# Second matrices of two experts indexed from fp32, in a kernel whose second half is reordered

### What is the reference?

```python
def attn(x):                                   # 16 heads of 128
    q, k, v = proj(Wq, bq), proj(Wk, bk), proj(Wv, bv)
    q, k = rotary(q), rotary(k)
    a = softmax(einsum('bhqd,bhkd->bhqk', q, k) * 128 ** -0.5)
    return einsum('bsd,ed->bse', einsum('bhqk,bhkd->bhqd', a, v), Wo) + bo

def ffn(x):                                    # 8 experts, FFN = 1024
    r = sigmoid(x @ Wg.T)
    i = top_k(r + bias, 2)
    w = r[i] / r[i].sum()
    for e in the two experts of a token:
        out += (silu(x @ W1[e].T) * (x @ W3[e].T) * w[e]) @ W2[e].T

x = layernorm(x + attn(x))
x = layernorm(x + ffn(x))
```

### What does the change do?

`CV_LIST` leaves out the W2 chunks of experts 1 and 6, so 64 conversions are left, four or five per head. W2 of a block is then fetched by two pairs of indexed DMAs: `pool_w2f` from the fp32 input, in bounds only for experts 1 and 6, and `pool_w2b` from the bf16 copy, in bounds only for experts 2 to 5, which waits until the first pair has landed. Fourteen more small VectorE steps compute their indices and the new order.

The second half is ordered anew. The transposes of a tile follow the next tile's projection, its router product comes one half tile later still, and ScalarE copies both halves of the transposed tile, except the last. There are three `ybuf` instead of four. The routing no longer waits for the stores of the tiles. The first two blocks both use set `a`, and the first loads of expert 7 are spread over the first blocks.

```diff
-DS_OH, DS_ONP, DS_END = 15, 43, 58
+DS_OH, DS_ONP, DS_END = 15, 47, 72
 NSEQ = 23
+SEQ_SET = [0, 0] + [(n + 1) % 2 for n in range(2, NSEQ)]
+SEQ_IDX = [SEQ_SET[:n].count(SEQ_SET[n]) for n in range(NSEQ)]
...
-    s_we = nc.dram_tensor("we_bf", [6 * 128, MLP * 2], BF16, kind="Internal").ap()
+    s_we = nc.dram_tensor("we_bf", [6 * 128, 2 * 16384], BF16, kind="Internal").ap()
+    s_w2 = nc.dram_tensor("w2_bf", [4 * 128, 16384], BF16, kind="Internal").ap()
...
+    w2ix = nc.alloc_sbuf_tensor("w2ix", [128, 2 * NSEQ], U32)
...
-    ybuf = [at(f"ybuf{i}", kb * K, D, F32) for i, kb in enumerate((168, 176, 152, 160))]
+    ybuf = [at(f"ybuf{i}", (160 + 8 * i) * K, D, F32) for i in range(3)]
...
-    onp = at("onp", 160 * K, 16 * 128, BF16)
-    rhd = at("rhd", 164 * K, 16 * 5 * NSEQ, BF16)
-    jcm = at("jcm", 164 * K, 64 * 7, F32)
...
-    CV_ORDER = (1, 6, 2, 5, 3, 4)
+    CV_LIST = [(e, i) for e in (1, 6, 2, 5, 3, 4) for i in range(8 if e in (1, 6) else 12)]
...
-    def pe_router(t, tt):
+    def pe_xT(t, tt):
         t.wait_ge(sem.dve_x1, tt + 1)
...
         else:
-            t.wait_ge(sem.act_xT, tt)
-            t.wait_ge(sem.dve_xT, tt)
+            t.wait_ge(sem.act_xT, 2 * tt)
         for dc in range(NDC):
             ins = t.transpose(tbank(6 + dc // 8)[:, (dc % 8) * 128:(dc % 8) * 128 + 128],
                               A(x1b[tt % 2], dc * 128, 128), id_bf.ap())
             if dc % 8 == 7:
                 ins.then_inc(sem.pe_xT, 1)
+
+    def pe_router(t, tt):
         for dc in range(NDC):
-            if dc == 0:
-                t.wait_ge(sem.act_xT, tt + 1)
-            elif dc == 8:
-                t.wait_ge(sem.dve_xT, tt + 1)
+            if dc % 8 == 0:
...
             ins = pe_mm(t, bank(4)[:, tt * 8:tt * 8 + 8], A(x1T, dc * 128, 128),
                         A(wg_sb, dc * NE, NE), tt == 0 and dc == 0, dc == NDC - 1)
         ins.then_inc(sem.pe_lg, 1)
...
-        gr = n % 2
+        gr = SEQ_SET[n]
         if w == 0:
             t.wait_ge(sem.act_silu, 2 * n)
         else:
@@ -502,7 +509,7 @@
         for dc in range(NDC):
             if dc % 8 == 0:
                 t.wait_ge(sem.dve_xgT, 2 * n + dc // 8 + 1)
-                t.wait_ge(wls[gr][2 * w + dc // 8], 16 * (n // 2 + 2))
+                t.wait_ge(wls[gr][2 * w + dc // 8], 16 * (SEQ_IDX[n] + 2))
...
     def pe_w2(t, n):
-        gr = n % 2
+        gr = SEQ_SET[n]
         t.wait_ge(sem.dve_gT, n + 1)
         for hb in range(4):
             if hb % 2 == 0:
-                t.wait_ge(wls[gr][4 + hb // 2], 16 * (n // 2 + 2))
+                t.wait_ge(wls[gr][4 + hb // 2], 16 * (2 * SEQ_IDX[n] + 3))
...
-        for u in range(16):
-            pe_oproj(t, u)
-            if u % 2 == 1 and u > 1:
-                pe_router(t, u // 2 - 1)
+        for tt in range(8):
+            pe_oproj(t, 2 * tt)
+            if tt >= 2:
+                pe_router(t, tt - 2)
+            pe_oproj(t, 2 * tt + 1)
+            if tt >= 1:
+                pe_xT(t, tt - 1)
+        pe_router(t, 6)
+        pe_xT(t, 7)
         pe_router(t, 7)
         pe_dispatch(t)
...
-    def dve_x1T(v, tt):
-        v.wait_ge(sem.pe_xT, 2 * tt + 2)
-        if tt > 0:
-            v.wait_ge(sem.pe_lg, tt)
+    def dve_x1T(v):
+        v.wait_ge(sem.pe_xT, 16)
+        v.wait_ge(sem.pe_lg, 7)
         v.tensor_copy(A(x1T, 1024, 1024), tbank(7)).then_inc(sem.dve_xT, 1)
...
         thj = A(dcst, C_THJ, 7).unsqueeze(1).to_broadcast([128, 64, 7])
         v.wait_ge(sem.pe_rank, 1)
-        v.wait_ge(sem.yst, 16 * 4)
-        v.wait_ge(sem.yso, 16 * 5)
         v.tensor_copy(rk_.ap(), bank(5)[:, 0:72]).then_inc(sem.dve_step, 1)
...
+        v.wait_ge(sem.dve_step, 62)
         v.tensor_copy(gidx.ap(), tok.ap()).then_inc(sem.dve_step, 1)
         v.tensor_tensor(sidx.ap(), sid.ap(), tok.ap(), ALU.add).then_inc(sem.dve_step, 1)
+        v.tensor_tensor(wi_.ap(), wi_.ap(), ne_.ap(), ALU.add).then_inc(sem.dve_step, 1)
+        v.tensor_scalar(sn_.ap(), ex, 3.5, None, ALU.subtract).then_inc(sem.dve_step, 1)
+        v.wait_ge(sem.dve_step, 67)
+        v.tensor_tensor(sn_.ap(), sn_.ap(), sn_.ap(), ALU.mult).then_inc(sem.dve_step, 1)
+        v.wait_ge(sem.dve_step, 68)
+        v.tensor_scalar(ne_.ap(), sn_.ap(), 6.25, 4096.0, ALU.is_equal,
+                        ALU.mult).then_inc(sem.dve_step, 1)
+        v.wait_ge(sem.dve_step, 69)
+        v.scalar_tensor_tensor(A(w2ix, 0, NSEQ), wi_.ap(), -128.0, ne_.ap(),
+                               ALU.add, ALU.add).then_inc(sem.dve_step, 1)
+        v.tensor_scalar(sn_.ap(), ne_.ap(), -1.0, 4224.0, ALU.mult,
+                        ALU.add).then_inc(sem.dve_step, 1)
+        v.wait_ge(sem.dve_step, 71)
+        v.tensor_tensor(A(w2ix, NSEQ, NSEQ), wi_.ap(), sn_.ap(),
+                        ALU.add).then_inc(sem.dve_step, 1)
...
         for tt in range(8):
             dve_ln(v, tt)
-            if tt > 0:
-                dve_x1T(v, tt - 1)
-        dve_x1T(v, 7)
+        dve_x1T(v)
...
             m8 = mv[tt % 2]
+            if tt > 0:
+                act_x1T(s, tt - 1, 0)
+                act_x1T(s, tt - 1, 1)
             s.wait_ge(sem.dve_mv, tt + 1)
             s.activation(A(m8, 2, 1), A(m8, 1, 1), AF.Ln,
                          bias=eps_c.ap()).then_inc(sem.act_lnv, 1)
             s.wait_ge(sem.act_lnv, tt + 1)
             s.activation(A(m8, 3, 1), A(m8, 2, 1), AF.Exp,
                          scale=-0.5).then_inc(sem.act_rstd, 1)
-            s.wait_ge(sem.pe_xT, 2 * tt + 1)
-            if tt > 0:
-                s.wait_ge(sem.pe_lg, tt)
-            s.copy(A(x1T, 0, 1024), tbank(6)).then_inc(sem.act_xT, 1)
             s.wait_ge(sem.dve_nmr, tt + 1)
-            s.activation(ybuf[tt % 4].ap(), ybuf[tt % 4].ap(), AF.Identity,
+            if tt == 7:
+                act_x1T(s, 7, 0)
+                s.wait_ge(sem.pe_lg, 8)
+                s.activation(sig.ap(), bank(4)[:, 0:64], AF.Exp,
+                             scale=-1.0).then_inc(sem.act_sig, 1)
+            s.activation(ybuf[tt % 3].ap(), ybuf[tt % 3].ap(), AF.Identity,
                          bias=A(m8, 4, 1), scale=A(m8, 3, 1)).then_inc(sem.act_yn, 1)
-        s.wait_ge(sem.pe_lg, 8)
-        s.activation(sig.ap(), bank(4)[:, 0:64], AF.Exp, scale=-1.0).then_inc(sem.act_sig, 1)
...
+    def act_x1T(s, tt, j):
+        s.wait_ge(sem.pe_xT, 2 * tt + j + 1)
+        if tt > 0:
+            s.wait_ge(sem.pe_lg, tt)
+        s.copy(A(x1T, j * 1024, 1024), tbank(6 + j)).then_inc(sem.act_xT, 1)
...
     def pool_convert(g, j):
-        e = CV_ORDER[j // 12]
-        col = (j % 12) * 4096
-        g.dma_start(s_we[(e - 1) * 128:e * 128, col:col + 4096],
+        e, col = CV_LIST[j][0], CV_LIST[j][1] * 4096
+        dst = (s_we[(e - 1) * 128:e * 128, col:col + 4096] if col < 2 * 16384 else
+               s_w2[(e - 2) * 128:(e - 1) * 128, col - 2 * 16384:col - 2 * 16384 + 4096])
+        g.dma_start(dst,
                     d_we[e * 128:e * 128 + 128, col:col + 4096],
                     max_dma_last_dim=8192).then_inc(sem.cv, 16)
...
+
+    def pool_w2f(g, n, lim_f):
+
+        for c in range(4, 6):
+            g.indirect_dma_start(
+                wbuf(SEQ_SET[n], c), None, d_we,
+                bass.IndirectOffsetOnAxis(ap=A(w2ix, NSEQ + n, 1), axis=0),
+                element_offset=c * 8192, bounds_check=lim_f,
+                oob_is_err=False).then_inc(wls[SEQ_SET[n]][c], 16)
+
+    def pool_w2b(g, n, lim_2):
+
+        for c in range(4, 6):
+            g.wait_ge(wls[SEQ_SET[n]][c], 16 * (2 * SEQ_IDX[n] + 2))
+            g.indirect_dma_start(
+                wbuf(SEQ_SET[n], c), None, s_w2, bass.IndirectOffsetOnAxis(ap=A(w2ix, n, 1), axis=0),
+                element_offset=(c - 4) * 8192, bounds_check=lim_2,
+                oob_is_err=False).then_inc(wls[SEQ_SET[n]][c], 16)
...
+            n_cv = 4 if h % 3 else 5
+            first = (13 * h + 2) // 3
             for j in range(2):
-                pool_convert(g, 5 * h + j)
+                pool_convert(g, first + j)
             if h % 2 == 0 and h // 2 + 2 < 8:
                 g.wait_ge(sem.pe_blk, NB0 + 10 * h)
                 pool_v(g, h // 2 + 2)
-            for j in range(2, 5):
-                if 5 * h + j < 72:
-                    pool_convert(g, 5 * h + j)
+            for j in range(2, n_cv):
+                if first + j < 64:
+                    pool_convert(g, first + j)
...
-        g.wait_ge(sem.act_ao, 2 * NH)
-        g.memset(A(ohx, 64, 8), 0.0).then_inc(sem.pool_z, 1)
         for c in range(2):
             pool_first(g, 0, c)
         pool_bias(g, 0)
         pool_bias(g, 1)
-        pool_first(g, 0, 2)
+        g.wait_ge(sem.pe_pv, 16 * NH)
+        for c in range(2, 4):
+            pool_first(g, 0, c)
+        g.wait_ge(sem.act_ao, 2 * NH)
+        g.memset(A(ohx, 64, 8), 0.0).then_inc(sem.pool_z, 1)
         for tt in range(2, 8):
             pool_bias(g, tt)
-        g.wait_ge(sem.yst, 16 * 4)
-        pool_first(g, 0, 3)
```

(161 more changed lines are left out.)

12 lines of the change are left out of this document (7 added, 5 removed).

### What does the profiler show before the change?

The page is one execution under the profiler, slowest core; times in us unless marked ns, Lnnn a source line. Parts: engine busy times, 40 slices in busy tenths (PEclk is TensorE's granted clock), DMA queues, the critical chain, the costliest instruction groups (busy, mean ns, idle before and its releaser), DMA issues.

```text
span 1953.3 us, 23996 instructions; the slowest of 8 cores (1908.7 to 1953.3 us)
## 1 busy us (share of the span) xinstructions
PE 1531.4 (78%) x8305; PEld 792.0 (41%) x8305; DVE 783.6 (40%) x1101; ACT 628.7 (32%) x838; POOL 335.5 (17%) x363
## 2 busy tenths in 40 slices
PE   4789999989799897998537773319978969789970
PEld 2445555545455454553113332104433434344430
DVE  0277777756677564777503225001111101101104
ACT  0156566645455454555501111001111111111114
POOL 4010101000000000101120100213322324223310
PEclk8999999999999898999868886659988989899985
DMA  9999999999999999999996326993598996999539
GB/s 121 173 120 116 117 120 113 120 113 123 116 115 120 114 120 115 115 115 111 185 199 159 120 83 133 173 167 65 144 299 248 296 284 159 295 278 239 149 47 362
DMA packets 73316, 310.74 MB, mean 159 GB/s; under 512 B 19568, under 2 KB 19696, under 8 KB 57456
## 3 DMA queue, kind: packets, MB, share of 16 engines
q0 software_dynamic: 66000, 267.03, 81.2%
q1 hardware_dynamic: 7200, 42.18, 5.7%
HBM read 607.03 MB, written 121.63 MB: 373 GB/s over the span
## 4 chain that ended last, share of the span: by engine, by line
PE 62%; DMA 20%; another core or an unknown queue 6%; issue 4%; DVE 4%; ACT 3%; POOL 1%; ACTq 0%; DVEq 0%; POOLq 0%; SPq 0%
PE pb L274 60%; DMA y_rows<-ost,sidx 9%; DMA xg<-x_rows,gidx 6%; DMA xT<-x_t 4%; ACT ex L989 1%; DVE fst L891 1%; DVE acc L626 1%; PE pb L490 1%; ACT ybuf L1040 1%; ACT ost L1076 1%; DMA y_rows<-ybuf 1%; DVE mx L588 1%; PE pb L515 0%; POOL xT L1139 0%
## 5 line engine op out<-in xcount | busy, mean ns | idle before, releaser
L274 PE MATMUL pb<-xT,wqk 128*128 128x512 bf16 x1536 | 397.2, 394 | 91.4 <-DMA wqk<-wqk_t 52.8
L989 ACT ACTIVATE ex<-pb,mq 128x1024 bf16<-128x1024 f32 x256 | 284.9, 1116 | 294.2 <-PE pb L274 287.7
L626 DVE TENSOR_TENSOR acc<-acc,ex 128x1024 f32<-128x1024 f32 x224 | 273.8, 1222 | 111.3 <-ACT ex L989 108.1
L274 PEld LDWEIGHTS pb<-xT,wqk 128*128 128x128 bf16 x1536 | 153.1, 101 | 282.7 <-issue 119.8
L274 PE MATMUL pb<-wv,xT 128*128 128x256 bf16 x2048 | 257.5, 276 | 1.5 <-ACT vbuf L957 1.3
L274 PEld LDWEIGHTS pb<-wv,xT 128*128 128x128 bf16 x2048 | 201.6, 99 | 59.9 <-issue 6.0
L1076 ACT ACTIVATE ost<-pb,gate 128x512 f32<-128x512 f32 x92 | 62.5, 688 | 361.7 <-PE pb L274 204.6
L274 PE MATMUL pb<-xT,aoT 128*128 128x512 bf16 x512 | 138.6, 439 | 43.1 <-DMA xT<-wo_t 42.8
L274 PE MATMUL pb<-w_b,xgT 128*128 128x512 bf16 x704 | 157.0, 381 | 19.4 <-DMA w_b<-we_bf,widx 19.4
L274 PE MATMUL pb<-w_a,xgT 128*128 128x512 bf16 x768 | 170.3, 380 | 0.2 <-DVE xgT L874 0.2
L274 PE MATMUL pb<-ex,vbuf 128*128 128x512 bf16 x512 | 153.7, 382 | 7.6 <-ACT ex L989 7.6
(11 more groups left out here) (148 smaller groups left out, 1398.2 us busy)
## 6 DMA issues: line engine op xcount, KB each, us to landing
we_bf<-we_t POOLq DMA_DIRECT2D x72, 1024.0 KB, 96.5
wqk<-wqk_t POOLq DMA_DIRECT2D x15, 1024.0 KB, 78.6
w_a<-we_t POOLq DMA_DIRECT2D x6, 2048.0 KB, 53.9
w_b<-we_t POOLq DMA_DIRECT2D x6, 2048.0 KB, 40.5
xT<-x_t POOLq DMA_DIRECT2D x32, 256.0 KB, 38.3
xT<-wo_t POOLq DMA_DIRECT2D x8, 1024.0 KB, 85.4
ybuf<-x_rows SPq DMA_DIRECT2D x8, 1024.0 KB, 10.7
y_rows<-ybuf SPq DMA_DIRECT2D x8, 1024.0 KB, 3.9
```

The lines of the kernel that those rows point to most:

```text
L274: return t.matmul(o, lhsT, rhs, start=first, stop=last, skip_group_check=True)
L626: v.tensor_tensor(acc.ap(), acc.ap(), ex[i % 4].ap(), ALU.add).then_inc(sem.dve_acc, 1)
L989: s.activation(ex[i % 4].ap(), pb[spair(h, kc)].ap(), AF.Exp, bias=mq[h % 2].ap(), scale=SCALE).then_inc(sem.act_exp, 1)
```

### How long did it take before?

| | |
|---|---|
| median of 3 runs (lowest, highest) | 1958.45 us (1954.9, 1963.19) |
| the profiled execution's own time; its span | 1955.3 us; 1953.3 us |
| spans of the 8 cores | 1908.7 to 1953.3 us |
| PE busy | 1531.4 us (78%) |
| TensorE waits for results to leave its banks, 1310 to 1905 us | 47.5 us, 8 times |
| TensorE waits for gathered tokens, 1310 to 1905 us | 23.5 us, 3 times |
| TensorE waits for a second matrix or W3 in set `b`, 1310 to 1905 us | 19.4 us, once |
| conversions `we_bf<-we_t` | 72 DMAs of 1024.0 KB each |

### What did the forecast say?

Bounds: the full software DMA queue in the heads, VectorE's copies in the output projection, waits for gathered tokens and a weight at the blocks' start. 80 + 30 + 5 + 45 - 35 = 125 us gives about 1833 us, range 1785 to 1882.

### Faster or slower?

The kernel now needs 3.7% less time.

The changed kernel takes 1885.11 us (median of 4 runs, 1874.41 to 1890.8) against 1956.68 us of the kernel before in the same comparison (4 runs, 1951.3 to 1963.19). The ratio is 0.9626, 95% interval 0.9571 to 0.9682: faster by about 73 us, not by the 125 us that were forecast, and just above the range of 1785 to 1882 us. The profiled execution took 1888.28 us; its slowest core is number 4, not 7, with a span of 1886.7 us.

What follows compares the result with a forecast made beforehand.

Steps and rivals of the forecast that it cites:

- the heads and the output weights: Heads and output projection: eight conversions fewer take 72 us from the full software DMA queue; 80 of 95.6 us of waits go.
- the projection, router and routing: Output projection and routing: copies leave TensorE's path, 30 us gained; routing loses its wait for stores, about 5 us gained.
- the start of the blocks: First blocks: two blocks of expert 0 need only weights already there, gathers stand behind one chunk; 45 of 75.6 us gained.
- the later blocks and the moved loads: Blocks: 20 us taken back for fp32 W2 loads and waiting pairs, 15 us for the first blocks' loads moved later.
- the price of the pairs and the fp32 bytes: Later blocks: four fp32 chunks at roughly double traffic and W2 pairs waiting ahead of scatters, together 20 us lost.
- The way to a slower kernel: Expert changes: fp32 chunks and pairs hold gathers and scatters, later waits double, heads gain nothing; about 1975 us; slower 0.02.

### Why was the prediction wrong?

The forecast was 1833 us, 125 us less than before, as a sum of 80 us in the heads and the output weights, 35 us in the projection, router and routing, 45 us at the start of the blocks, less 35 us for the later blocks and the moved loads. Measured were about 73 us (1885.11 us, ratio 0.9626).

**The main cause: the second matrix (W2) is loaded by a pair of DMAs into one buffer, with a wait of GpSimd between them.** The engine that stands there also issues the gathers, scatters and weight loads. With single bf16 loads and everything else in the same order the kernel took 1778.15 us (ratio 0.9096); with pairs and still no fp32 bytes 1848.78 us (0.9463). (Both keep 64 conversions and load as many bytes of W1 in place of W2, so they are measurements, not usable kernels.) A wait of GpSimd put into the kernel with single loads, until the block's W2 had landed and with no DMA more, cost 2.2% of the time before, 42 us (0.9313, compared on another chip). The additional out-of-bounds DMAs alone cost 0.6%, which is not clear of the noise. In the changed kernel the longest such stand was 41 us, and a scatter whose rows were ready at 1411 us left at 1444.5. ScalarE can't fill the next rows until the scatter has read the last ones, and TensorE's wait for those rows doubled from 47.5 to 100.0 us. The windows of the changed kernel and of the one with single loads, from the first product of a block to the last (length, busy time of the engines, then clock, DMA share, GB/s):

```profile
1107.00:1830.00 723.00, 546.29 (x2748) 254.63 (x2745) 73.14 (x115) 87.92 (x139) 242.27 (x230) 0.88 0.72 185
```

```profile
1096.00:1715.00 619.00, 535.18 (x2760) 254.07 (x2760) 73.59 (x115) 88.80 (x139) 195.93 (x183) 0.93 0.82 216
```

The DMA engines are busy for about the same time in both (0.72 x 723 = 521 us, 0.82 x 619 = 508 us, estimates from these rows). What grew is the time in which they had nothing to do.

**The step that failed is the price of the pairs and the fp32 bytes.** The prediction took back 20 us for both in the later blocks. Counted from the first gather to the end, mean over the cores, they cost 782.1 - 682.8 = 99 us: 66 us the pairs (748.9 - 682.8), 33 us the fp32 bytes. A wait of GpSimd alone brought 44 of the 66 (726.9 - 682.8). The sum did name pairs that wait for each other ahead of the scatters, but gave them no price of their own: one 20 us stood for them and for four chunks of fp32 traffic. The way to a slower kernel tied them to the changes of expert and let the later waits double. For ScalarE's rows they did, but it took the gains in the heads to be lost, and they were not; for its end at about 1975 us it gives no sum.

The stands are not confined to the chunks in bounds. On the slowest core of the changed kernel GpSimd stood over 1 us in the pairs of 16 of the 23 blocks, 231 us in all, and in 14 of them (155 us) the first load moved nothing. It waits all the same until that load has come through the queue, behind the W1 and W3 chunks that other blocks have there.

**The start of the blocks: the order was worth what was forecast, but the pairs took it back.** Two first blocks of one expert and gathers ahead of most loads were to gain 45 us of 75.6 us of waits (56.2 for gathered tokens, 19.4 for a weight), less 15 us for loads moved later. With all 72 conversions and single loads the reordered kernel is 720.1 - 684.9 = 35 us shorter behind the first gather. In the changed kernel TensorE waits there 21.6 us for gathered tokens, 37.7 for W2 and 9.3 for other weights, 68.6 us. The 37.7 us are new: the first two blocks wait for the second load of their pairs, which is out of bounds for their expert and stands in the queue behind chunks of expert 7. On the eight cores this wait is 33 to 48 us. No run takes it away alone.

**The price of the fp32 bytes.** The kernel without them was 1.6%, 32 us, faster. In the queue of the slowest core the four fp32 chunks took 13.6, 11.1, 13.7 and 9.7 us from the landing ahead of them to their own, bf16 chunks 6.8 us (median of 38), which makes some 21 us: the 20 us of the prediction would have been right for the bytes alone. A longer first load also lengthens GpSimd's stand (26.3 and 49.8 us in the two pairs that were in bounds), which may be the rest; it was not tested apart.

**The heads: right, but the size nearly right by luck.** Eight conversions fewer were to save 72 us of queue and 80 of 95.6 us of waiting. With single loads, 72 against 64 conversions took 1865.12 and 1778.15 us, ratios 0.952 and 0.9096: 83 us. The waits are 65 us of it: that for the heads' weights fell from 51.7 us to nothing, that for the output weights only from 37.7 to 24.4 us, which the prediction had expected to go nearly as far as the other. Another 14 us are a term that the prediction did not have, the clock: the same 1536 matmuls of the heads' weights took 382.6 us in place of 396.5. In the changed kernel TensorE was busy 99.65 us of 100 at a granted clock of 1.00 (2.4 GHz) in the window at 700 us, where before the change it had been busy 85.84 us at 0.91, standing between heads. The matmuls of the heads' and of the output weights, first with 72 and then with 64 conversions, both with single loads and the new order:

```profile
L278 PE MATMUL pb<-xT,wqk 128*128 128x512 bf16 x1536 | 396.5, 393 | 90.1 <-DMA wqk<-wqk_t 51.7
...
L278 PE MATMUL pb<-xT,aoT 128*128 128x512 bf16 x512 | 125.3, 406 | 37.7 <-DMA xT<-wo_t 37.7
```

```profile
L279 PE MATMUL pb<-xT,wqk 128*128 128x512 bf16 x1536 | 382.6, 383 | 36.6 <-DMA xT<-x_t 31.5
...
L279 PE MATMUL pb<-xT,aoT 128*128 128x512 bf16 x512 | 122.5, 400 | 24.4 <-DMA xT<-wo_t 24.4
```

The Trainium skill, TensorE: Matmul & The Clock Gate, section Part 1: The HAM clock gate, says that "the default state is throttled, and activity releases the throttle"; by that rule fewer stops give back clock, and the two windows agree.

**The projection and the routing: right, a little low.** 35 us were forecast; with all 72 conversions kept, the reordered kernel issues its first gather at 1167.1 us instead of 1213.3, 46 us earlier. TensorE's wait for the copied tile went from 37.6 us (31.2 for VectorE's half, 6.4 for ScalarE's) to 2.1. Here too the clock gave something that was not in the sum: the 512 matmuls of the projection took 138.6 us before (439 ns each) and 125.3 us (406 ns each) with the new order and the same 72 conversions. The granted clock was 0.84 from 1000 to 1190 us before and 0.91 from 1000 to 1140 us in that kernel.

In all, means of the cores to the first gather and behind it: -85 us by the conversions (1167.1 to 1082.4), -46 by the order up to the first gather, -35 by the order behind it (720.1 to 684.9), and against them +97 us by the pairs and the fp32 bytes (684.9 to 782.1), together -69 us. W2 of two experts from fp32 costs in the blocks more than its eight conversions bring: without it, with all 72 conversions, the kernel takes 1865.12 us, 1.1% less than with it.

### What carries over to other kernels?

When two DMAs may write one buffer and only one of them is in bounds, a wait between them is paid by everything that the issuing engine issues next, even when neither moves a byte. Price such a wait by what stands in the queue at that moment (here up to 24 us where the first load moved nothing, 41 us where it moved fp32 bytes) and by the number of times it is passed, not by the bytes of the rare case. Whoever waits for the data also waits for the place of the second load in the queue (37.7 us in the first two blocks). Freeing a full queue early in this kernel was worth it (83 us for eight conversions of 9 us each), but the substitute must not bring a wait into the in-order engine that feeds the later stage. A single indexed load per chunk, measured with other bytes of the same size, kept all of the gain and needed no place in the order for a second one.

### What did the runs show of the hardware?

- The line "HBM read" of the profile counts what an indexed load would read, in bounds or not. It is 590.25 MB with single loads and 783.19 MB both in the changed kernel and in the one in which no fp32 load is in bounds. The difference of 192.94 MB is what 46 loads of 128 rows x 8192 x 4 bytes would be (192.94 MB). Where the 46 additional loads had all indices out of bounds and a target of only 24 elements per row, it is 590.82 MB, again just what they would have read. So the growth from 607.03 MB before to 783.19 MB after is hardly traffic (only four of the 46 loads were in bounds on the slowest core), and would have misled whoever explained the loss by it. The line of the kernel with pairs but no fp32 bytes:

```profile
HBM read 783.19 MB, written 113.25 MB: 487 GB/s over the span
```

- An indexed load that is wholly out of bounds still leaves packets: the 46 more in the kernel with the additional DMAs alone raise the count under 512 B from 19440 to 26064, 144 each. They took about 1 us of GpSimd each and made the stage behind the first gather 7 us longer, which is not clear of the noise. The page of that kernel, and of the one with single loads:

```profile
DMA packets 77765, 302.39 MB, mean 168 GB/s; under 512 B 26064, under 2 KB 26192, under 8 KB 61904
```

```profile
DMA packets 71140, 302.35 MB, mean 170 GB/s; under 512 B 19440, under 2 KB 19568, under 8 KB 55280
```

- Here a full queue cost more than its excess: removing 8 x 9 us of transfers from the heads brought 83 us of the total. TensorE, no longer stopped between heads, ran the same 1536 matmuls in 382.6 us instead of 396.5 (383 and 393 ns each).
